# Router rows of C22 behind VectorE's fourth sum; no negated rows

**Profile.** One profiled execution on the slowest core, in us unless ns is written; L12 is line 12 of the kernel. 1 busy time (PEld: TensorE's weight loads), 2 busy tenths in 40 slices (PEclk: granted clock), 3 DMA queues, 4 the chain that ended last, 5 costly groups with the idle time before them and its releaser, 6 DMA issues.

```text
span 355.5 us, 5982 instructions; the slowest of 8 cores (352.4 to 355.5 us)
## 1 busy us (share of the span) xinstructions
PE 338.2 (95%) x1931; PEld 292.8 (82%) x1931; DVE 266.2 (75%) x713; ACT 183.2 (52%) x509; POOL 128.4 (36%) x160
## 2 busy tenths in 40 slices
PE   5869999999999999999999999999999999999996
PEld 5758887778888777878668999899898998999874
DVE  3978789998979995468878669396585775856746
ACT  2847999999987898256734032222331333221120
POOL 9147977777764666046500400300302003000000
PEclk9889999999999999999999999999999999999999
DMA  6992707300003012106001000304004021020006
GB/s 147 256 281 68 167 14 242 114 2 0 3 1 123 1 42 78 59 1 185 2 0 29 32 2 4 119 0 124 0 2 121 2 78 44 2 64 2 0 2 236
DMA packets 14703, 23.56 MB, mean 66 GB/s; under 512 B 3568, under 2 KB 5872, under 8 KB 14192
## 3 DMA queue, kind: packets, MB, share of 16 engines
q1 hardware_dynamic: 14672, 23.17, 21.9%
HBM read 20.28 MB, written 2.10 MB: 63 GB/s over the span
## 4 chain that ended last, share of the span: by engine, by line
PE 74%; DVE 11%; DMA 4%; ACT 4%; POOL 3%; issue 2%; SPq 2%; DVEq 0%; POOLq 0%; ACTq 0%
PE banks L897 23%; PE banks L735 22%; PE banks L664 15%; DVE probs L1508 4%; DMA wk_raw<-Wk 4%; PE banks L892 3%; PE banks L577 2%; PE banks L757 2%; PE banks L587 2%; DVE pT L1338 2%; ACT probs L1127 1%; PE banks L707 1%; SPq L494 1%; DVE xrow L1686 1%; POOL wk L1845 1%
## 5 line engine op out<-in xcount | busy, mean ns | idle before, releaser
L897 PEld LDWEIGHTS banks<-w2s,hid 128*128 128x128 f32 x576 | 76.4, 189 | 2.6
L897 PE MATMUL banks<-w2s,hid 128*128 128x270 f32 x576 | 77.7, 289 | 0.0
L1228 ACT ACTIVATE hid<-hid_raw 128x512 fp32r<-128x512 f32 x32 | 20.2, 633 | 93.9 <-DVE hid_raw L1568 93.9
L1952 POOL TENSOR_TENSOR w_raw<-w_raw 128x256 f32<-128x256 f32 x28 | 24.2, 865 | 116.0 <-DMA w_raw<-Wf 114.3
L1686 DVE TENSOR_TENSOR xrow<-banks,xrow 128x540 f32<-128x540 f32 (+1 forms) x64 | 45.0, 709 | 19.1 <-PE banks L897 18.4
L1127 ACT ACTIVATE probs<-probs,neg_top 128x154 f32<-128x154 f32 x128 | 52.5, 418 | 3.1 <-DVE neg_top L1508 3.0
L735 PE MATMUL banks<-xops,w1s 128*128 128x512 f32 x210 | 53.0, 393 | 0.0
L735 PEld LDWEIGHTS banks<-xops,w1s 128*128 128x128 f32 x210 | 38.3, 188 | 7.7 <-DVE hid_raw L1568 0.5
L1508 DVE CUSTOM_DVE_ANT_0 probs<-banks,bias,rstd 128x154 f32<-128x154 f32 x128 | 40.6, 373 | 4.4 <-PE banks L577 2.9
L1906 POOL TENSOR_TENSOR normed<-probs,inv_total 128x512 f32<-128x512 f32 x32 | 33.4, 1043 | 21.9 <-DVE inv_total L1517 21.7
L577 PE MATMUL banks<-keys,qT 128*128 128x308 f32 x128 | 27.6, 326 | 4.5 <-DVE qT L1338 2.7
(11 more groups left out here) (155 smaller groups left out, 603.7 us busy)
## 6 DMA issues: line engine op xcount, KB each, us to landing
w_raw<-Wf SPq DMA_DIRECT2D x16, 512.0 KB, 4.1
out<-xrow SPq DMA_DIRECT2D x8, 256.0 KB, 2.2
wq_raw<-Wq SPq DMA_DIRECT2D x4, 256.0 KB, 12.2
wk_raw<-Wk SPq DMA_DIRECT2D x4, 256.0 KB, 11.5
xT_raw<-xT SPq DMA_DIRECT2D x4, 256.0 KB, 8.1
xrow<-x SPq DMA_DIRECT2D x4, 256.0 KB, 12.3
wv_raw<-Wv SPq DMA_DIRECT2D x1, 1024.0 KB, 15.6
xT_raw<-xT SPq DMA_DIRECT2D x1, 1024.0 KB, 5.9
```

Of the source, the lines that this page charges most:

```text
L897: done = pe.matmul(y_place(p, t, s)[:, half, 0:DZ // 2], rows, w2(p, i, b)[:, cols], start=(i == 0 and m == 0), stop=(i == 1 and m == 2))
L1952: nc.gpsimd.tensor_tensor(own[:, to, :], own[:, one, :], own[:, two_, :], op).then_inc(w1_sums, 1)
```

**Timings so far.**

| what | value |
|---|---|
| device time, median of 3 runs | 356.86 us (356.1 to 357.0) |
| span of the profiled execution, slowest core | 355.5 us (cores 352.4 to 355.5 us) |
| TensorE matmul busy | 338.2 us, 95% |
| VectorE busy | 266.2 us, 75% |
| ScalarE busy | 183.2 us, 52% |
| GpSimd busy | 128.4 us, 36% |
| chain that ended last, by engine | TensorE 74%, VectorE 11% |
| granted TensorE clock, mean of cores | 0.990 to 0.995 |

**Reference program.**

```python
def _mole(x, W, b, A, Bm, Rw):
    gates = jax.nn.softmax(jnp.einsum('bsd,de->bse', x, Rw), axis=-1)
    base = jnp.einsum('bsd,dh->bsh', x, W) + b
    z = jnp.einsum('bsd,edr->ebsr', x, A)
    zg = z * jnp.transpose(gates, (2, 0, 1))[..., None]
    lora = jnp.einsum('ebsr,erh->bsh', zg, Bm)
    return base + SCALING * lora
...
x = x + _L0_xattn_ref(_layernorm(x), ctx_1024, ctx_1024, mask, Wq, Wk, Wv, Wo)
h = jax.nn.relu(_mole(_layernorm(x), W1, b1, A1, B1, R1))     # 512 -> 2048
x = x + _mole(h, W2, b2, A2, B2, R2)                          # 2048 -> 512
```

**Modification.** In pairs 1 to 7 the router pass of C22 went into the bank of p5 before u4 read it, so that C12, which contains u4, needed that share taken out again by a pass over negated rows `zsT1_minus`. Now u4 reads the bank behind p5 alone (`p5_full`), the router pass of C22 comes behind u4 and goes into the same bank, and C22 is summed after it. The passes over negated rows and ScalarE's copy that made those rows are gone. In the order of TensorE the router pass of C22 stands behind `f2(p, 0, 3)` (in the first pair behind `f2(0, 1, 0)`), and in that of VectorE the sum of C22 behind `add_y(p, 0, 3)` (behind the sum of C21).

```diff
                     if p == 0:
                         pe.wait_ge(zs_copied, nth_z(0, t))
                         pe.wait_ge(wlo["lora"], LORA)
-                    if block == C12 and p > 0:
-                        pe.wait_ge(minus_copied, 1)
-                        pe.matmul(place[:, :], b1s[:, (j + 1) * P:(j + 2) * P], zsT1_minus[:, :],
-                                  start=False, stop=False)
-                    pe.matmul(place[:, :], b1s[:, j * P:(j + 1) * P], zsT[t][:, :],
-                              start=False, stop=True).then_inc(c_full[block], 1)
+                    if block == C22 and p > 0:
+                        pe.wait_ge(u4_done, p)
+                    pe.matmul(place[:, :], b1s[:, j * P:(j + 1) * P], zsT[t][:, :], start=False, stop=True,
+                              skip_group_check=(block == C22 and p > 0)).then_inc(c_full[block], 1)
...
                     pe.wait_ge(c_summed[C22], p)
-                    if p > 1:
-                        pe.wait_ge(u4_done, p - 1)
-                    else:
+                    if p == 1:
                         pe.wait_ge(xop1_lo, SUB)
                     w_ready(p, S1)
-                    product(e_bank, w_op(p, S1), x_op(T1), True)
+                    product(e_bank, w_op(p, S1), x_op(T1), True, True).then_inc(p5_full, 1)
...
                 p5(1)
-                f1_lora(1, C22)
                 p4(1)
                 f2(0, 1, 0)
+                f1_lora(1, C22)
                 p3(1)
...
                     p6(p + 1)
-                    f1_lora(p + 1, C22)
                     f2(p, 0, 2)
                     p4(p + 1)
                     f2(p, 0, 3)
+                    f1_lora(p + 1, C22)
                     f2(p, 1, 0)
...
-                copy_minus()
                 relu(0, C22)
                 w1_high(2, ORDER[0])
                 relu(1, C22)
...
                 def u4(p):
-                    dve.wait_ge(c_full[C22], p + 1)
+                    dve.wait_ge(p5_full, p)
                     dve.wait_ge(u3_done, p)
...
                 u3(1)
+                u4(1)
                 relu(0, C22)
-                result(1, C22)
                 w2_low(1)
                 add_y(0, 1, 0)
                 result(1, C21)
-                u4(1)
+                result(1, C22)
                 w1_low(2, ORDER[0])
...
                     u4(p + 1)
-                    result(p + 1, C22)
                     if p + 2 < PAIRS:
                         w1_low(p + 2, ORDER[0])
                     add_y(p, 0, 3)
+                    result(p + 1, C22)
                     w2_low(p + 1)
```

More of the change, by code:

```diff
@@ L327, in build @@
         zsT1 = mem.over(zsT1_at, "zsT1", [STACK, TILE], F32R)
-        zsT1_minus = mem.over(xn_at, "zsT1_minus", [STACK, TILE], F32R)
         xops = mem.over(xops_at, "xops", [P, 2, 5, 2, TILE], F32R)
@@ L399, in build @@
         z_summed = sem("z_summed")
-        part_full, part_kept, minus_copied = sem("part_full"), sem("part_kept"), sem("minus_copied")
-        p6_full, p7_full = sem("p6_full"), sem("p7_full")
+        part_full, part_kept = sem("part_full"), sem("part_kept")
+        p5_full, p6_full, p7_full = sem("p5_full"), sem("p6_full"), sem("p7_full")
         u2_done, u3_done, u4_done = sem("u2_done"), sem("u3_done"), sem("u4_done")
@@ L1189, in keep @@
                     copy((base_of[n] if p < 1 else base)[:, :], a_bank[:, :]).then_inc(part_kept, 1)
[L1191 to L1196, removed]
                 def w1_high(p, n):
```

**Forecast.** The prediction took TensorE to bound the kernel where the change acts. Its terms, 5 x 0.25 + 0.4 - 0.23 = +1.4 us, gave a forecast of 358.2 us, with a range of 356.2 to 359.6 us.

**Effect.** New time over old: 1.0037, so close to no change.

The changed kernel takes 358.19 us (median of 8 runs, 357.77 to 376.45) against 356.93 us for the kernel before on the same chip (8 runs, 356.1 to 357.29): a ratio of 1.0037 with a 95% interval of 1.0025 to 1.0048, so it is slower by some 1.3 us.

What follows compares the result with a forecast made beforehand.

Steps and rivals of the forecast that it cites:

- That TensorE bounds the part, so a pass left out counts: Middle of the feed-forward part: TensorE never stops, so seven passes left out spare 0.23 us each, 1.6 us in all.
- That the router pass of C22 only moves: TensorE's order: the router pass of C22 changes place only; no time was given for it.
- That the sum behind the addition makes TensorE stop once a round: Last second-layer group of a pair: C22's 0.60 us sum delays the addition it needs, so TensorE stops some 0.48 us.
- That it costs a net 0.25 us a round: Five of the six rounds: TensorE's stop less the pass spared comes to +0.25 us per pair.
- That the first pair costs 0.4 us: First pair: C22's ReLU ahead of C21's on ScalarE makes an addition some 0.55 us later, costing about +0.4 us.
- That the last round gains 0.23 us: Last of the six rounds: with no weights to split, it gains 0.23 us.
- The strongest way to the other side: Margin holds or record order absorbs the wait; all seven passes saved, 355.3 us; faster by over 0.3% got 0.15.

**Why the prediction was right, and where its terms were off.**

The main cause of the measured +1.3 us is the new place of C22's sum in VectorE's order. With that one line moved in the kernel before, and nothing else, the time rose to 359.4 us (ratio 1.0073), and the stretch of the trace that holds the change (from the transposes of the second set of routed rows to those of the third) by 2.6 us. Against it stand 0.27 us a round that TensorE is spared in the changed kernel, 1.6 us in six rounds, and the first pair adds 0.3 us. The passes left out, alone, brought the time down to 355.9 us (0.9966). The forecast was 358.2 us, and 358.19 us was measured, but that closeness is luck: of the three terms of its sum one was too large by 0.56 us (the five middle rounds), one had the wrong sign, an error of 0.56 us the other way (the last round), and only the third (the first pair) was off by no more than 0.1 us.

**That TensorE bounds the part, so a pass left out counts.** Right in the five middle rounds, where leaving out the passes alone took the round from 23.00 to 22.80 us. With the sum of C22 in the changed kernel put still later, so that no wait was left in the round, it took 22.74 us: one pass less is worth 0.26 us where TensorE never waits. The forecast read the nearly empty list of TensorE's waits, a single one of 0.2 us, as a proof that it never waits. That single wait was the one place where VectorE already set the pace, and there (the last round) the pass left out alone brought nothing: the wait grew from 0.24 to 0.48 us.

**That the router pass of C22 only moves.** The forecast gave this move no price, and booked what TensorE is spared to the pass left out. In the changed kernel it is the move that pays. The pass left out stood in the stretch of TensorE that now ends in a wait, where a pass less gives nothing; the router pass moved into that stretch, out of the one in which TensorE sets the pace. The kernel with the sum moved alone and the changed kernel both take 6.48 us from the addition of the fourth row group to the loads that wait, and 16.93 and 16.64 us from there to the same addition of the next round. The count of one pass a round came out, its place was not the forecast's. This is read from the two traces; no run had the move alone.

**That the sum behind the addition makes TensorE stop once a round.** Right in place and cause. In this stretch VectorE idles (0.51 us) ahead of the addition of the first tile's fourth row group. The sum of 0.60 us ahead of that addition ran wholly in idle time: with it moved away, in the kernel before, 1.10 us of idle time stood there in place of 0.51. The same sum behind the addition pushes the addition that the last row group waits for. In the kernel before, that addition ended at 218.72 us and the loads that need it began at about 218.89, half way through a row of 24 that lasts from 217.32 to 220.45: a margin of 0.17 us. In the changed kernel they began at 218.75 us, right behind the addition's end at 218.70, and idled 0.36 us for it. Putting the sum behind that addition too took the wait away and the round from 23.13 to 22.74 us.

**That it costs a net 0.25 us a round.** This is the term that was too large: measured 0.13 to 0.14 us, 0.69 us in five rounds in place of 1.25. The stop was taken as 0.48 us and the pass as 0.23. In the trace, the loads of the two last groups take 3.52 us up to the next product's (216.72 to 220.24) in place of 3.13 (217.32 to 220.45), which is 0.39 us. The rest of the round got shorter by 0.26 us. The loads began 0.46 us late (218.75, where half of 3.13 behind 216.72 is 218.29), close to the forecast's 0.48, but ran closer together afterwards (218.75 to 220.24, 1.49 us, where half of 3.13 is 1.57), and so gave back 0.07 us. The Trainium skill, "TensorE: Matmul & The Clock Gate", section "Step-by-step: what each phase is for", says that TensorE pulls weight loads ahead of running matmuls. The trace agrees in the first pair of the changed kernel, where the loads idle 0.51 us and the matmuls only 0.29, in this timeline:

```profile
195.56 1.56 PEld L891 LDWEIGHTS banks<-w,hid 128*128 128x128 f32 x12 [0.51 <-DVE xrow L1672]
195.57 1.78 PE L891 MATMUL banks<-w,hid 128*128 128x270 f32 x12 [0.29 <-DVE xrow L1672]
```

What the wait cost is near the idle time of the loads and not that of the matmuls. In the first pair the row groups around it took 5.20 us up to the next product's loads (191.86 to 197.06) in place of 4.65 (192.82 to 197.47), so 0.55 us for an idle time of 0.51; in the round it was 0.39 us for 0.36.

**That the first pair costs 0.4 us.** Nearly right: measured +0.29 us. The forecast's reason was that ScalarE's ReLU of C22 now stands ahead of that of C21. It stood there before too; what is new is that VectorE forms the sum of C22 behind that of C21, so that ScalarE's ReLU of C21 has to wait for both sums. The effect is the one forecast, 0.42 us in place of 0.55: the addition begins 13.99 us behind those transposes of the second set of routed rows (194.80 - 180.81) in place of 13.57 (195.03 - 181.46). The row in the changed kernel shows VectorE waiting 0.62 us for ScalarE where before it had not waited:

```profile
193.59 0.69 DVE L1608 SCALAR_TENSOR_TENSOR hid<-hid_raw,hid 128x512 fp32r<-128x512 f32 x1 [0.62 <-ACT hid L1215]
```

With the passes left out alone this part got shorter by 0.21 us. This term was not tested by a run of its own.

**That the last round gains 0.23 us.** This is the step that failed, and in its sign: the last round lost 0.33 us. The forecast argued that without weights to split VectorE has room. It has, for the addition of the last row group, whose loads ran without a pause (24 loads from 332.37 us in 3.20 us). But in this round no product of a next pair stands between the last group and the first group of the last pair, so that group waits for the third addition of the second tile, at the end of the same chain of VectorE. The timeline of the kernel after:

```profile
327.91 0.72 DVE L1672 TENSOR_TENSOR xrow<-banks,xrow 128x540 f32<-128x540 f32 x1 [1.44 <-PE banks L891]
...
328.55 0.68 DVE L1554 TENSOR_TENSOR hid_raw<-banks,sum 128x512 f32<-128x512 f32 x1
...
334.25 1.48 DVE L1608 SCALAR_TENSOR_TENSOR hid<-hid_raw,hid 128x512 fp32r<-128x512 f32 x2
...
335.65 1.34 DVE L1672 TENSOR_TENSOR xrow<-banks,xrow 128x540 f32<-128x540 f32 x2
336.41 1.23 PEld L886 LDWEIGHTS banks<-w2s,hid 128*128 128x128 f32 x6 [0.84 <-DVE xrow L1672]
```

From the addition at 327.91 to the one at 335.65 are 7.74 us; before the change they were 7.14 (327.86 to 335.00):

```profile
327.86 0.72 DVE L1686 TENSOR_TENSOR xrow<-banks,xrow 128x540 f32<-128x540 f32 x1 [1.12 <-PE banks L897]
...
335.00 1.51 DVE L1686 TENSOR_TENSOR xrow<-banks,xrow 128x540 f32<-128x540 f32 x2
335.76 1.23 PEld L892 LDWEIGHTS banks<-w2s,hid 128*128 128x128 f32 x6 [0.24 <-DVE xrow L1686]
```

The 0.60 us between them is C22's sum. TensorE already waited 0.24 us at this point before. It therefore loses the whole 0.60 us, less the 0.28 us by which the chain starts earlier in its round (10.56 us behind the round's first addition in place of 10.84), as the router pass of C22 no longer stands ahead of it. With the sum moved alone and that pass in its old place the figure was 10.84, and the round lost the 0.60 us in full. With the sum and the ReLU of C22 taken out of this one round in the changed kernel, the wait fell to 0.23 us and the stretch from 163.1 to 162.5 us.

**The strongest way to the other side**, that the thin margin would hold and seven full passes be saved (355.3 us), did not come. Even with the passes left out and nothing moved, 355.9 us was reached.

**What to carry to other kernels.**

An in-order engine's idle time serves only what stands in the program ahead of the wait that ends it. Before moving an instruction across such a wait, ask which later instruction has the least slack until another engine needs it, not how busy the engine is on average (VectorE: 75%). When a list of waits on the bounding engine is almost empty, look at the one entry that is left: it marks the place where the next delay counts in full. Ahead of such a wait a pass taken out gives nothing, and a pass moved in costs nothing as long as the wait is longer than it. And a change with a gain and a loss should be priced round by round, first and last round by themselves, as their neighbours differ.

**What the runs showed of the hardware.**

VectorE's split of a 128x512 weight piece, both inputs in SBUF, takes 0.68 us as a rule. In the changed kernel's first pair one took 1.22 to 1.23 us on every core, while GpSimd summed weights. The timeline:

```profile
195.97 4.27 POOL L1938 TENSOR_TENSOR w_raw<-w_raw 128x256 f32<-128x256 f32 x4 [19.46 <-DMA w_raw<-Wf]
...
197.18 1.23 DVE L1324 TENSOR_TENSOR w1s<-w_raw,w1s 128x512 fp32r<-128x512 f32 x1
...
198.33 0.71 DVE L1672 TENSOR_TENSOR xrow<-banks,xrow 128x540 f32<-128x540 f32 x1
198.52 1.22 PEld L734 LDWEIGHTS banks<-xops,w1s 128*128 128x128 f32 x6 [0.23 <-issue]
```

The addition at 198.33, with one input in PSUM, kept its 0.71 us in the same time. The split ended at 198.41, and the product that needs its pieces began to load at 198.52 after a pause of 0.23 us, and on three other cores the pause is there too. It explains little of the first pair's +0.29 us: the split was as slow on all eight cores, but on four (0, 1, 3 and 4) VectorE reached it earlier and the product did not pause, and these took 20.87 to 20.91 us from the transposes of the second route to the first round, the other four 20.91 to 20.95. The Trainium skill, "GPSIMD Engine Reference", section "1. Specifications", says that GpSimd shares its SBUF interfaces with VectorE and that they contend when VectorE has two SBUF inputs. The rows agree with it, but no run took GpSimd's work away, so the cause is argued and not shown.
